# Skip term and sum of live and dead states by accumulating transfers, with new orders on all engines

## The chip, the cores and the metric

One core of one Trainium2 chip runs the whole kernel. The metric is the device time of one execution in microseconds. The core has five engines that run their own instruction streams and meet at semaphores: TensorE (PE), VectorE (DVE), ScalarE (ACT), GpSimd (POOL) and SyncE (SP). TensorE's clock has two levels, 1.2 and 2.4 GHz; the profile gives the granted clock as a share of the full one. 16 DMA engines move data for the queues of SP, ACT and POOL.

## What is computed

Token ids (32 sequences of 512) pick rows of 256 from a table. One layer follows: a bidirectional Mamba block on the normed rows, added to them, and then an attention and mixture-of-experts block, added again. The change lies in the Mamba block. For each sequence and each of two directions:

```python
xz = jnp.einsum('bld,ed->ble', x, Win)          # x is the normed row
u, z = jnp.split(xz, 2, axis=-1)
uc = silu(conv4(u) + convb)                     # 512 channels
x_dbl = jnp.einsum('bld,ed->ble', uc, Wx)
dt = softplus(x_dbl[..., :16] @ Wdt.T + bdt)
Bv, Cv = x_dbl[..., 16:48], x_dbl[..., 48:]
# per step, 32 states per channel
h = jnp.exp(dt_t[..., None] * A) * h + (dt_t * u_t)[..., None] * B_t[:, None, :]
y_t = jnp.einsum('bdn,bn->bd', h, C_t)
y = (ys + uc * Dp) * silu(z)
out = jnp.einsum('bld,ed->ble', y, Wout)
```

The two directions are normed, joined and projected once more (Wfuse).

## The kernel before, in words

The kernel has three stages one after the other: the Mamba stage (`mamba_stage`), the attention stage and the expert stage. Only the first is touched. All arithmetic is in float32, with products by Win split in two parts of float32r (three matmuls in place of one).

The Mamba stage works on one sequence and one direction at a time, called slot t = 2 s + d. Tiles hold channels on the 128 partitions, in MD = 4 chunks, and the 512 time steps along the row, so a full tile such as `v`, `y`, `wk`, `tp`, `qq` is 128 x 2048. NP = 2 pairs of chunks are handled in one instruction in many places. Each engine has its own program, written by hand as a loop over sequences with two slots in its body (`slots`), and the order of calls in it is the order of work. Much of the work of slot t + 1 stands between parts of slot t.

The states: for these inputs all but the first of the 32 states decay to nothing within one step, which is tested per slot (`dead_test`, `dead_mask`, from sums that TensorE makes in `dead_sums` and `dead_count`). The first state is the live one; it is scanned by VectorE (`scan`, L861, on `y` = decays and `tp` = inputs) and multiplied by C (`outputs`, L879). The others give the dead part, dt times the sum of B C over those states (`dead_part`, L870, reading `pss`, `dall` and `v`, into `qq`). If the test fails, a loop over the states (`more_states`) adds them into `qq`; it is not entered here.

Before the change, VectorE goes on in `dead_part` with the skip term: `qq = (qq + dp) * uc` (L874, one instruction for each chunk), `sums` adds `tp` and `qq` (L917, one for each pair), and `gate` multiplies by `zs` (L926) into `yz`, which TensorE projects (`out_proj`, L666). Then comes `softplus` for slot t + 1 (L846 and L849 for each pair), `dead_mask` and `softplus_end` (L854), which makes `v` = dt of slot t + 1; then the convolution of slot t + 2 (`conv`, L806, twelve instructions), and so on. `ln_stats` (L782, L786) and `xt_low` (L793) stand once in two slots.

GpSimd: `scan_inputs` makes `wk = v * uc` (L326) and `tp = wk * B` (L330) for four chunks, once `v` is ready; `gather` copies ids and issues four indirect loads (L278, L281); `ln_scale` (L289 to L294) makes scale and shift of the first norm; `add_rows` issues the transfer that accumulates a finished slot's rows `fb` into DRAM (L319); `row_scale` makes the root for the inner norm (L301); `keep_residual` makes the rows `h0c` (L308).

ScalarE: `uc_silu`, `z_silu`, `xd_copy`, `ln_apply`, `v_copy`, the parts of the softplus, `finish`, `last_tap_and_bias` (first operation on the next `uc`), `project_copies` (fo and sq from the output projection), `decays` (L476), and two loads of its function table.

TensorE: `in_proj` (half 1 is z, half 0 is the next u; L618), `fusion` (L688), `x_dbl` (L627), `dt_proj` (L635), `row_squares` (L677), `turn_x` (transposes, L603), `dead_sums` (L642), `dead_count` (L649), `state_sum` (L658), `out_proj` (L666).

SP: `broadcast` stores the rows B and C of a slot (`bc`) and loads them back over all partitions (`bb`, L203, 512 KB), once `xd` is there; `store_residual` writes `h0c` (L208, 512 KB) once in two slots.

## Time and profile before

| | us |
|---|---|
| median of 3 runs | 4105.2 (4103.22 to 4106.66) |
| the profiled execution | 4104.26 |
| its span, first to last instruction | 4102.7 |

| engine | busy us | share of the span |
|---|---|---|
| PE, matmul | 3861.7 | 94% |
| PE, weight load | 2880.4 | 70% |
| DVE | 3597.1 | 88% |
| ACT | 2803.0 | 68% |
| POOL | 2360.9 | 58% |

The mean granted TensorE clock is 0.918. The Mamba stage ends at about 2424 us. Busy time of TensorE is modelled, as matmuls are pipelined, so a busy TensorE is not one at its peak. Idle time of an engine counts only where it is on the path that sets the end. In a timeline, a start minus the start before it is the time that a step really takes, since the busy times of neighbours overlap a little.

### The profile page before, as it was taken

The page shows a single profiled execution, that of the slowest core. Times are in us where ns is not written, and L with a number is a line of the kernel's source. Part 1 is how long each engine was busy: PE and PEld are TensorE (multiplying, and loading weights), DVE is VectorE, ACT ScalarE, POOL GpSimd, SP SyncE. Part 2 cuts the span into 40 slices and gives each one's busy share as a digit, 9 for nine tenths or more (in the row PEclk, how much of TensorE's full clock was granted, in tenths as well). Part 3 has the DMA queues.
Part 4 walks back from the last instruction along what each step waited for, and adds up shares of the span by engine and source line. Part 5 has one row for each costly group of instructions (what it writes and reads, how often), then busy time and mean ns, then how long its engine had stood idle before and what let it go on. Part 6 is the DMA issues. An engine that isn't in the chain of part 4 may idle for free. (4 is left out here: it accounts for less than half of the span.)

```text
span 4102.7 us, 69921 instructions
## 1 busy us (share of the span) xinstructions
PE 3861.7 (94%) x19212; PEld 2880.4 (70%) x19213; DVE 3597.1 (88%) x6830; ACT 2803.0 (68%) x4602; POOL 2360.9 (58%) x2013
## 2 busy tenths in 40 slices
PE   6999999999999999999999969999999699999998
PEld 4666666666666666666666637777777588888887
DVE  7999999999999999999999948998998566666665
ACT  5777777777777777777777847777776345444444
POOL 2555545555455554555655566777777455555555
PEclk8898989898888888888988879999999799999999
DMA  2221222222222212222112222222222455555555
GB/s 73 46 49 35 53 45 51 49 39 49 45 52 47 44 46 43 55 45 50 43 40 55 45 54 78 95 95 91 90 98 80 137 95 94 90 102 95 85 94 86
DMA packets 198462, 272.58 MB, mean 66 GB/s; under 512 B 23377, under 2 KB 143058, under 8 KB 198354
## 3 DMA queue, kind: packets, MB, share of 16 engines
q0 software_dynamic: 94432, 130.60, 17.8%
q1 hardware_dynamic: 100480, 138.48, 12.0%
q10 hardware_dynamic: 3442, 2.21, 0.2%
q8 instruction: 50, 0.82, 0.1%
q14 instruction: 58, 0.48, 0.0%
HBM read 121.07 MB, written 150.14 MB: 66 GB/s over the span
## 5 line engine op out<-in xcount | busy, mean ns | idle before, releaser
L618 PE MATMUL pj<-xt,win 128*128 128x512 f32 x3144 | 934.7, 458 | 49.4 <-DVE xt L793 27.1
L618 PEld LDWEIGHTS pj<-xt,win 128*128 128x128 f32 x3144 | 684.5, 221 | 275.4 <-issue 53.1
L2011 POOL DMA_INDIRECT out<-e_y,e_to x272 | 473.5, 1741 | 365.7 <-ACT e_y L2117 305.3
L806 DVE SCALAR_TENSOR_TENSOR uc<-pj,convw,uc 128x511 f32<-128x511 f32 (+2 forms) x780 | 516.8, 728 | 5.4 <-ACT uc L411 5.4
L326 POOL TENSOR_TENSOR wk<-v,uc 128x512 f32<-128x512 f32 x260 | 347.5, 1336 | 281.2 <-DVE v L854 280.4
L301 POOL TENSOR_TENSOR r<-r,neg_half 128x4 f32<-128x4 f32 x64 | 76.1, 1189 | 667.1 <-ACT r L387 667.1
L666 PE MATMUL po<-yz,wout 128*128 128x512 f32 x1024 | 456.6, 599 | 0.0
L2062 PE MATMUL e_p<-e_w,e_a 128*128 128x256 f32 x3264 | 416.0, 284 | 0.7 <-DVE e_a L2172 0.7
L2062 PEld LDWEIGHTS e_p<-e_w,e_a 128*128 128x128 f32 x3264 | 393.7, 188 | 10.8 <-DVE e_a L2172 1.7
L2050 PE MATMUL e_p<-e_xt,e_w 128*128 128x512 f32 x1632 | 395.5, 398 | 4.5 <-DVE e_xt L2164 2.4
L666 PEld LDWEIGHTS po<-yz,wout 128*128 128x128 f32 x1024 | 189.3, 190 | 262.9 <-issue 262.9
L330 POOL TENSOR_TENSOR tp<-wk,bb 128x512 f32<-128x512 f32 x260 | 343.3, 1321 | 30.5 <-POOL wk L326 19.8
L2050 PEld LDWEIGHTS e_p<-e_xt,e_w 128*128 128x128 f32 x1632 | 303.5, 189 | 75.5 <-issue 6.3
L2170 DVE CAST e_a<-e_af 128x512 fp32r<-128x512 f32 x272 | 118.2, 434 | 250.6 <-ACT e_af L2110 246.4
L1283 POOL DMA_INDIRECT expert_in<-a_xs,a_idx x256 | 252.7, 987 | 97.6 <-issue 88.4
L861 DVE TENSOR_TENSOR_SCAN tp<-y,tp 128x512 f32<-128x512 f32 x256 | 291.7, 1197 | 0.0
L2110 ACT ACTIVATE e_af<-e_p 128x512 f32<-128x512 f32 x272 | 162.2, 599 | 189.5 <-PE e_p L2050 187.9
L484 ACT ACTIVATE fo<-po 128x512 f32<-128x512 f32 x128 | 76.6, 598 | 300.0 <-PE po L666 300.0
L2117 ACT ACTIVATE e_y<-e_p,e_share 128x256 f32<-128x256 f32 x272 | 114.3, 471 | 240.9 <-PE e_p L2062 240.9
L874 DVE SCALAR_TENSOR_TENSOR qq<-qq,dp,uc 128x512 f32<-128x512 f32 x256 | 260.5, 1075 | 0.0
L281 POOL DMA_INDIRECT g<-in_table,idc x136 | 213.7, 1572 | 60.0 <-issue 32.6
L627 PE MATMUL px<-uc,wx 128*112 128x512 f32 x520 | 234.0, 592 | 0.0
(243 smaller groups left out, 8806.4 us busy)
## 6 DMA issues: line engine op xcount, KB each, us to landing
e_x<-expert_in SPq DMA_DIRECT2D x138, 260.0 KB, 2.6
bb<-bc SPq DMA_DIRECT2D x65, 512.0 KB, 6.0
h_rows<-fb POOLq DMA_DIRECT2D x64, 512.0 KB, 7.2
h_rows<-h0c SPq DMA_DIRECT2D x32, 512.0 KB, 6.0
a_h<-h_rows SPq DMA_DIRECT2D x128, 128.0 KB
out<-a_bs SPq DMA_DIRECT2D x128, 128.0 KB
bc<-xd SPq DMA_DIRECT2D x65, 128.0 KB, 2.3
e_w1s<-in_moe_w POOLq DMA_DIRECT2D x9, 512.0 KB, 5.2
```

Of the source, the lines that this page charges most:

```text
L326: pool.tensor_tensor(wk[:, m, :], v[:, m, :], uc[d][:, m, :], ALU.mult).then_inc(S["dtu_ok"], 1)
L330: pool.tensor_tensor(tp[:, m, :], wk[:, m, :], bb[d][:, 0, :], ALU.mult).then_inc(S["tp_ok"], 1)
L618: i = mm(pj[m][:], win[d][wp][:, k, c:c + P], xt[xp][:, k, :], start=(k == 0 and n == 0), stop=(k == KD - 1 and n == 2))
L627: i = mm(px[0:NXR, :], wx[d][:, m, :], uc[d][:, m, :], start=(m == 0), stop=(m == MD - 1))
L666: i = mm(po[k][:], wout[d][:, m, k * P:(k + 1) * P], yz[:, m, :], start=(m == 0), stop=(m == MD - 1))
L806: stt(uc[d][:, m, to], pj[m][:, of], convw[d][:, m, tap:tap + 1], uc[d][:, m, to], ALU.mult, ALU.add).then_inc(S["cv"], 1)
L861: nc.vector.tensor_tensor_scan(tp[:, m, step], y[:, m, step], tp[:, m, step], 0.0, ALU.mult, ALU.add).then_inc(S["h_ok"], 1)
L874: stt(qq[:, m, :], qq[:, m, :], dp[d][:, m:m + 1], uc[d][:, m, :], ALU.add, ALU.mult).then_inc(S["q2_ok"], 1)
L1283: pool.indirect_dma_start(out=xd_dram, out_offset=bass.IndirectOffsetOnAxis(ap=idx[:, k, j:j + 1].bitcast(U32), axis=0), in_=xs[c % SENDS] ...
L2011: pool.indirect_dma_start(out=out, out_offset=bass.IndirectOffsetOnAxis(ap=to[n][:, j:j + 1].bitcast(U32), axis=0), in_=y[n][:, j, :], in_ ...
L2050: o = mm(p1[m][:], w1[i][wp][:, k, m * P:(m + 1) * P], xt[xp][:, k, :], start=(k == 0 and s == 0), stop=(k == KD - 1 and s == 2))
L2062: o = mm(p2[n][:, j, :], a[ap][:, m, (n * HT + j) * P:(n * HT + j + 1) * P], w2[i][wp][:, m, :], start=(m == 0 and s == 0), stop=(m == MF ...
```

## The change

- VectorE's L874 and L917 are gone. `dead_part` reads `wk` (= dt times uc) in place of `v`, so `qq` is already multiplied by `uc`.
- The skip term: ScalarE scales `uc` by `dp` in place (`skip`, four instructions), and GpSimd issues two transfers from `uc` to `qq` that add on arrival (`add_input`, semaphore `mix`), SBUF to SBUF, 512 KB each.
- The sum: GpSimd issues two transfers from `qq` to `tp` that add on arrival (`add_states`, `summed`), 512 KB each. They wait for `outputs` and for VectorE to have passed `more_states`, which itself waits for `mix`. `gate` waits for both.
- `scan_inputs` makes four `wk` first and then four `tp`, in one piece, once a slot, with the wait for `bb` between them.
- The gather and the first norm (`ln_stats`, `ln_scale`, `ln_apply`) move: the norm of sequence s + 2 is done in slot 2 s + 1, and the gather stands in the slots with d = 0.
- ScalarE: `project_copies` moves from `back` into the next `front`, split in two, between SiLUs and the skips. `last_tap_and_bias` waits for `mix`.
- TensorE: `x_dbl`, `fusion`, `out_proj` and the u projection are split and interleaved; `dead_sums` comes behind the first half of the u projection.
- VectorE: half of `softplus` stands ahead of `gate`, half behind it.

```diff
@@ gpsimd
-            def scan_inputs(t, d, tiles=range(MD)):
-                pool.wait_ge(S["bcast"], 16 * (t + 1))
-                for m in tiles:
-                    pool.wait_ge(S["dt_ok"], t + 1)
-                    pool.tensor_tensor(wk[:, m, :], v[:, m, :], uc[d][:, m, :], ALU.mult).then_inc(S["dtu_ok"], 1)
+            def scan_inputs(t, d):
+                pool.wait_ge(S["dt_ok"], t + 1)
+                for m in range(MD):
+                    pool.tensor_tensor(wk[:, m, :], v[:, m, :], uc[d][:, m, :], ALU.mult).then_inc(S["dtu_ok"], 1)
                 pool.wait_ge(S["bcast"], 16 * (t + 1))
+                for m in range(MD):
                     pool.wait_ge(S["dtu_ok"], MD * t + m + 1)
...
+            def add_input(t, d):
+                for h in range(NP):
+                    mm = slice(2 * h, 2 * h + 2)
+                    wait_apart(pool, S["q_ok"], NP * t + h + 1)
+                    wait_apart(pool, S["du_ok"], MD * t + 2 * h + 2)
+                    pool.wait_ge(S["c_tab"], 1)
+                    pool.dma_start(qq[:, mm, :].rearrange("p m n -> p (m n)"),
+                                   uc[d][:, mm, :].rearrange("p m n -> p (m n)"), accum_op=ALU.add
+                                   ).then_inc(S["mix"], 16)
+            def add_states(t):
+                wait_apart(pool, S["hc_ok"], t + 1)
+                wait_apart(pool, S["ms_ok"], t + 1)
+                pool.wait_ge(S["c_tab"], 1)
+                for h in range(NP):
+                    mm = slice(2 * h, 2 * h + 2)
+                    pool.dma_start(tp[:, mm, :].rearrange("p m n -> p (m n)"),
+                                   qq[:, mm, :].rearrange("p m n -> p (m n)"), accum_op=ALU.add
+                                   ).then_inc(S["summed"], 16)
@@ gpsimd, slots
-                    if d == 0:
-                        ln_scale(s + 1)
+                    add_input(t, d)
                     if not first:
                         add_rows(t - 2, d, s - 1)
+                    add_states(t)
+                    if d == 0:
+                        keep_residual(s + 1)
+                    else:
+                        ln_scale(s + 2)
                     if not (first and d == 0):
                         row_scale(t - 1)
                     if d == 0:
-                        scan_inputs(t + 1, 1, range(2))
-                        keep_residual(s + 1)
-                        scan_inputs(t + 1, 1, range(2, MD))
-                    else:
-                        pool.wait_ge(S["gt_ok"], 2 * t + 4)
                         gather(s + 2)
-                        scan_inputs(t + 1, 0)
+                    scan_inputs(t + 1, 1 - d)
@@ scalar
-                        act.wait_ge(S["q2_ok"], MD * (t - 2) + m + 1)
+                        act.wait_ge(S["mix"], 16 * NP * (t - 1))
...
+            def skip(t, d, tiles):
+                for m in tiles:
+                    act.wait_ge(S["dtu_ok"], MD * t + m + 1)
+                    act.activation(uc[d][:, m, :], uc[d][:, m, :], ACT.Copy, scale=dp[d][:, m:m + 1]
+                                   ).then_inc(S["du_ok"], 1)
...
+            def front(t, d, copies):
                 uc_silu(t, d, range(2))
+                if copies:
+                    project_copies(t - 2, range(1))
+                if not (isinstance(t, int) and t == 0):
+                    skip(t - 1, 1 - d, range(2))
                 z_silu(t, d, range(2))
                 uc_silu(t, d, range(2, MD))
+                if not (isinstance(t, int) and t == 0):
+                    skip(t - 1, 1 - d, range(2, MD))
+                if copies:
+                    project_copies(t - 2, range(1, KD))
+                z_silu(t, d, range(2, MD))
                 xd_copy(t, d)
@@ tensor, front
                 in_proj(t, d, 1, range(2))
+                x_dbl(t, d, range(2))
+                in_proj(t, d, 1, range(2, MD))
+                x_dbl(t, d, range(2, MD))
                 if back > 1:
-                    fusion(t - 2, d)
-                x_dbl(t, d)
-                in_proj(t, d, 1, range(2, MD))
+                    fusion(t - 2, d, (0,))
                 dt_proj(t, d)
-                if back > 1:
-                    row_squares(t - 2)
                 if turn:
                     turn_x(s_next)
+                if back > 1:
+                    fusion(t - 2, d, (1,))
+                    row_squares(t - 2)
...
-                dead_sums(t, d)
-                in_proj(t + 1, 1 - d, 0, range(MD))
+                in_proj(t + 1, 1 - d, 0, range(2))
+                dead_sums(t, d)
+                in_proj(t + 1, 1 - d, 0, range(2, MD))
                 dead_count(t)
+                if back > 0:
+                    out_proj(t - 1, 1 - d, range(1))
                 state_sum(t)
                 if back > 0:
-                    out_proj(t - 1, 1 - d)
+                    out_proj(t - 1, 1 - d, range(1, KD))
@@ vector, dead_part
-                    stt(qq[:, mm, :], over_pair(pss[:]), dall[:], v[:, mm, :], ALU.mult, ALU.mult
+                    dve.wait_ge(S["dtu_ok"], MD * t + 2 * h + 2)
+                    stt(qq[:, mm, :], over_pair(pss[:]), dall[:], wk[:, mm, :], ALU.mult, ALU.mult
                         ).then_inc(S["q_ok"], 1)
-                for m in range(MD):
-                    dve.wait_ge(S["q_ok"], NP * t + m // 2 + 1)
-                    stt(qq[:, m, :], qq[:, m, :], dp[d][:, m:m + 1], uc[d][:, m, :], ALU.add, ALU.mult
-                        ).then_inc(S["q2_ok"], 1)
@@ vector, slots
                     conv(t + 1, 1 - d)
-                    if d == 0:
-                        ln_stats(s + 1)
                     dead_part(t, d)
                     scan(t, d)
                     bc_product(t + 1, 1 - d)
                     outputs(t, d)
+                    dve.wait_ge(S["mix"], 16 * NP * (t + 1))
                     more_states(t, d)
+                    dve.nop().then_inc(S["ms_ok"], 1)
                     if d == 0:
                         xt_low(s + 1)
-                    sums(t)
+                    else:
+                        ln_stats(s + 2)
+                    dead_test(t + 1, 1 - d)
+                    softplus(t + 1, (0,))
                     gate(t, d)
-                    dead_test(t + 1, 1 - d)
-                    softplus(t + 1)
+                    softplus(t + 1, (1,))
                     dead_mask(t + 1, 1 - d)
                     softplus_end(t + 1)
```

## Rows read from the trace of the kernel before

**Rows 1.** Busy time by stretch: us, engines (instructions), granted clock, DMA share, GB/s.
```profile
core 0: us, PE busy (x) PEld busy (x) DVE busy (x) ACT busy (x) POOL busy (x), PEclk, DMA share, GB/s
1000.00:1500.00 500.00, 486.26 (x1750) 329.21 (x1750) 493.54 (x608) 385.35 (x593) 272.48 (x209) 0.88 0.22 45
```

**Rows 2.** Timeline, VectorE, a slot: start, busy us, line, operation, count, idle before.
```profile
1011.94 7.95 DVE L806 SCALAR_TENSOR_TENSOR uc<-pj,convw,uc 128x511 f32<-128x511 f32 x12
...
1049.15 7.95 DVE L806 SCALAR_TENSOR_TENSOR uc<-pj,convw,uc 128x511 f32<-128x511 f32 x12
...
1059.41 4.89 DVE L874 SCALAR_TENSOR_TENSOR qq<-qq,dp,uc 128x512 f32<-128x512 f32 x4
...
1072.56 2.36 DVE L917 TENSOR_TENSOR tp<-tp,qq 128x1024 f32<-128x1024 f32 x2
1074.84 2.35 DVE L926 TENSOR_TENSOR yz<-tp,zs 128x1024 f32<-128x1024 f32 x2
1077.23 0.16 DVE L823 TENSOR_TENSOR dgt<-alb,px 128x4 f32<-128x4 f32 x1
...
1082.30 0.15 DVE L829 TENSOR_REDUCE dct<-px 128x1 f32<-128x4 f32 x1
...
1084.82 7.95 DVE L806 SCALAR_TENSOR_TENSOR uc<-pj,convw,uc 128x511 f32<-128x511 f32 x12
```

**Rows 3.** Timeline, TensorE, the same slot, one turn, and the last slot's row sums.
```profile
1032.68 1.97 PE L603 MATMUL pj<-ident,xn 128*128 128x128 f32 x8
...
1052.56 3.16 PE L618 MATMUL pj<-xt,win 128*128 128x512 f32 x12
...
1067.18 2.53 PE L677 MATMUL pss<-ones,sq 128*128 128x1 f32 x16
1070.26 1.86 PE L642 MATMUL px<-xmax,wdta 16*128 16x1 f32 x8 [0.55 <-DVE xmax L815]
1072.05 7.22 PE L618 MATMUL pj<-xt,win 128*128 128x512 f32 x24
...
2378.65 1.95 PE L677 MATMUL pss<-ones,sq 128*128 128x1 f32 x16
2381.85 1.30 PE L642 MATMUL px<-xmax,wdta 16*128 16x1 f32 x8 [1.26 <-DVE xmax L815]
```

**Rows 4.** Groups of instructions from 1000 to 2000 us, the skip operations.
```profile
L874 DVE SCALAR_TENSOR_TENSOR qq<-qq,dp,uc 128x512 f32<-128x512 f32 x108 | 109.5, 1071 | 0.0
```

**Rows 5.** Timeline, ScalarE, in the same slot.
```profile
1059.86 1.15 ACT L424 ACTIVATE uc<-uc 128x512 f32<-128x512 f32 x2
1062.72 0.60 ACT L430 ACTIVATE xd<-px 112x512 f32<-112x512 f32 x1 [1.72 <-PE px L627]
```

**Rows 6.** Timeline, GpSimd: gather, first product, first row behind the products.
```profile
1005.01 0.89 POOL L278 COPY idc<-ids 128x4 int32 x1 [0.94 <-DVE dgt L825]
...
1014.11 1.29 POOL L326 TENSOR_TENSOR wk<-v,uc 128x512 f32<-128x512 f32 x1
...
1024.82 0.51 POOL L289 TENSOR_SCALAR r<-mv 128x4 f32<-128x4 f32 x1
```

**Rows 7.** Timeline, GpSimd, an accumulating transfer issued alone at the stage's end.
```profile
2409.00 1.43 POOL L319 DMA_DIRECT2D h_rows<-fb  x1
```

**Rows 8.** Busy time by half microseconds behind that issue, columns as in rows 1.
```profile
2411.00:2411.50 0.50, 0.00 (x0) 0.00 (x0) 0.00 (x0) 0.00 (x0) 0.50 (x1) 0.50 1.13 63
...
2413.00:2413.50 0.50, 0.00 (x0) 0.00 (x0) 0.00 (x0) 0.12 (x1) 0.00 (x0) 0.50 1.22 197
...
2414.00:2414.50 0.50, 0.00 (x0) 0.00 (x0) 0.00 (x0) 0.00 (x0) 0.00 (x0) 0.50 0.80 123
```

**Rows 9.** DMA issues from 70 to 95 us, bb alone: count, size, us to landing.
```profile
bb<-bc SPq DMA_DIRECT2D x1, 512.0 KB, 4.7
```

**Rows 10.** Landing of fb's transfers: five beside bb (1000 to 1200 us), two alone (2400 to 2420).
```profile
DMA to landing us min/median/max: 5.8/8.3/8.4
...
DMA to landing us min/median/max: 5.8/5.9/6.0
```

**Rows 11.** Half a microsecond with bb and the residual's store: us, granted clock, DMA share, GB/s.
```profile
123.50:124.00 0.50, 0.50 1.06 377
```

More of the change, by code:

```diff
@@ L145, in mamba_stage @@
           u_ps a_ok z_ps z_ok uc_ok xd_ps xd_ok bc_ok bcast xd_st dt_ps v_ok vc_ok y_ok l_ok w_ok g_ok
-          d0_ok dt_ok dtu_ok tp_ok da_ok h_ok hc_ok q_ok q2_ok yv_ok yz_ok xm_ok qd_ps gt_ok ct_ok cnt_ps
+          d0_ok dt_ok dtu_ok tp_ok da_ok h_ok hc_ok q_ok du_ok mix ms_ok summed yz_ok xm_ok qd_ps gt_ok ct_ok cnt_ps
           fl_ok s_ps o_ps fo_ok sq_ok ss_ps rv_ok rr_ok f_ps fin_ok h1_st acc gt2 e_bc e_da e_tp e_h e_hc e_y""".split()
@@ L476, in decays, with project_copies @@
                     act.activation(y[:, m, :], v[:, m, :], ACT.Exp, scale=amat[d][:, m, 0:1]).then_inc(S["da_ok"], 1)
-            def project_copies(t):
-                for k in range(KD):
+            def skip(t, d, tiles):
[3 more added lines that the diff above has]
+                                   ).then_inc(S["du_ok"], 1)
+            def project_copies(t, parts):
+                for k in parts:
                     act.wait_ge(S["o_ps"], KD * t + k + 1)
@@ L541, in _ @@
             last_tap_and_bias(0, 0, range(MD))
-            front(0, 0)
+            front(0, 0, False)
             scan_weights()
@@ L549, in _ @@
             softplus_log(0)
-            back(0, 0, False)
+            back(0, 0, 1)
             def slots(s, first):
@@ L554, in slots @@
                     t = 2 * s + d
-                    front(t + 1, 1 - d, s + 1 if d == 0 else None)
+                    front(t + 1, 1 - d, not (first and d == 0))
                     more_states(t, d)
@@ L571, in slots @@
                         finish(t - 1, 1 - d)
-                    back(t + 1, 1 - d, True)
+                    back(t + 1, 1 - d, s + 2 if d == 1 else None)
             slots(0, True)
@@ L576, in _ @@
                 slots(s, False)
+            project_copies(2 * NSEQ - 1, range(KD))
             row_var(2 * NSEQ - 1)
@@ L620, in in_proj, with x_dbl @@
                     i.then_inc(S[ps], 1)
-            def x_dbl(t, d):
+            def x_dbl(t, d, tiles):
                 if not (isinstance(t, int) and t == 0):
                     pe.wait_ge(S["fl_ok"], 3 * t)
-                for m in range(MD):
+                for m in tiles:
                     pe.wait_ge(S["uc_ok"], MD * t + m + 1)
                     i = mm(px[0:NXR, :], wx[d][:, m, :], uc[d][:, m, :], start=(m == 0), stop=(m == MD - 1))
-                i.then_inc(S["xd_ps"], 1)
+                if MD - 1 in tiles:
+                    i.then_inc(S["xd_ps"], 1)
             def dt_proj(t, d):
@@ L658, in state_sum, with out_proj @@
                 mm(pss[:], smask0[:], bcp[:], start=True, stop=True).then_inc(S["s_ps"], 1)
-            def out_proj(t, d):
-                for k in range(KD):
+            def out_proj(t, d, parts):
+                for k in parts:
                     if k == 0 and not (isinstance(t, int) and t == 0):
@@ L679, in row_squares, with fusion @@
                 i.then_inc(S["ss_ps"], 1)
-            def fusion(t, d):
+            def fusion(t, d, halves=range(2)):
                 pe.wait_ge(S["fo_ok"], KD * (t + 1))
                 pe.wait_ge(S["sq_ok"], KD * (t + 1))
-                for h in range(2):
+                for h in halves:
                     for jj in range(2):
@@ L838, in over_pair, with softplus @@
                 return row.unsqueeze(1).to_broadcast([P, 2, SEQ])
-            def softplus(t):
-                for h, mm in pairs():
+            def softplus(t, halves=range(NP)):
+                for h in halves:
+                    mm = slice(2 * h, 2 * h + 2)
                     dve.wait_ge(S["w_ok"], NP * t + h + 1)
@@ L910, in more_states @@
                     dve.nop()
-            def sums(t):
-                for h, mm in pairs():
-                    dve.wait_ge(S["hc_ok"], t + 1)
-                    dve.wait_ge(S["q2_ok"], MD * t + 2 * h + 2)
-                    tt(tp[:, mm, :], tp[:, mm, :], qq[:, mm, :], ALU.add).then_inc(S["yv_ok"], 1)
             def gate(t, d):
```

20 lines of the change are left out of this document (8 added, 12 removed).

## The prediction

> **What bounds the kernel now.** I read the stretches by stage first, then one slot of the scan stage engine by engine. The scan stage consists of 64 slots, one for each sequence and direction. In it VectorE is busy 493.5 of 500 us and TensorE 486.3 at a mean granted clock of 0.88, ScalarE 385, GpSimd 272; the DMA engines 22% [rows 1]. Two engines look full. VectorE's timeline decides: from one convolution to the next no row has idle time, so a slot is the plain sum of its instructions, 35.7 us from 1049.15 to 1084.82; the slot before it, which also carries the statistics of the norm and the low part of x, is 37.2 us from 1011.94 [rows 2]. The mean is 36.4. TensorE is full only by name: it waits for VectorE now and then (0.55 us ahead of L642), and its rows are stretched where the clock falls behind the projection of dt and the squares (1.8 us for the row sums of L642 that take 1.3 elsewhere) [rows 3]. The attention and expert stages are not touched, so everything happens in the 64 slots.
>
> **What VectorE gives up.** Per slot the four skip operations of L874, 1.01 us each, are 4.1 us [rows 4], and the two additions of L917 2.3 us [rows 2]: 6.4 us. Only nops are added. VectorE's own sum falls to 30.0 us. If nothing else came late, this would be 410 us; I don't expect it, for the removed work comes back as a wait.
>
> **What the other engines get.** ScalarE gets four scalings of 128x512 per slot, bounded by its SiLU rows, 1.15 us for two: 2.3 us [rows 5]. It has 23% idle, 1.7 us of it right ahead of the copy of x_dbl, and the projection's copies (2.2 us, priced at four such rows) move from in front of the decays to in between. The copy of x_dbl, which starts at +13.6 now [rows 5], stays there within a microsecond. I cost this at nothing; without that cover it would be 2.3 us. GpSimd gets four more DMA issues of 1.4 us [rows 7], 5.6 us per slot. It has 46% idle, but its order matters: the issues stand behind the eight products of scan_inputs, 10.7 us from 1014.11 to 1024.82, and ahead of the gather, 9.1 us from 1005.01 to 1014.11 [rows 6]. In the slots with a gather it will be through at about 20 (issue of `summed`) + 2.9 + 3.5 (residual and root, an allowance) + 9.1 = 35.5, just in time for the next products; in a slot of 34 it would cost 1.5 us. The first norm moved up takes no instruction away, and no row of VectorE waits for it: nothing.
>
> **The new chain.** Counted from v ready (the convolution starts):
> 1. GpSimd's eight products end at 10.7 [rows 6]; only then are the two `mix` transfers issued (qq and the scaled uc are ready at about 10 to 11).
> 2. From issue to the first bytes are 2.0 us: issued at 2409.0, engines busy from 2411.0 [rows 7, 8]. Data start at 12.7.
> 3. VectorE reaches its new wait for `mix` at +18.6 (1072.56 less 1049.15, less the 4.8 us of L874 in that slot [rows 2]). Behind this wait are queued the norm work, dead test, softplus and gate; GpSimd's add_states waits for it too, so `summed` is issued at about 20, and gate waits for both of its halves.
> 4. No row shows an accumulating transfer on the chip. The nearest is the accumulation of 512 KB into DRAM, alone at the stage's end: all engines busy from 2411.0 to 2414.5, 3.5 us, with a slow start (63 GB/s) and then 197 GB/s, at which 524 KB take 2.65 us; landed at 5.9 us from the issue, 0.4 behind its data, another 0.2 until it is seen [rows 7, 8, 10]. The lower end is 1.4 us, the rate of 377 GB/s that a plain store reaches beside another transfer [rows 11]; the upper end is 3.5 us, the slow start included. I take the steady 2.65: here too two operands are read for one that is written, and in those rows it is the engines that are full (1.22), while the slow start may be DRAM's.
> 5. All transfers share the same engines. Between the first data and the end of `summed` lie two mix and two summed, the rows of fb (issued between them on the same queue, 2.65), bb, which lands after 4.7 us when alone [rows 9], 3.2 of it data if 1.5 is start and end, and in every second slot the residual's store (1.4 at 377 GB/s, 0.7 as a mean). That they add up rather than overlap: fb lands after 8.3 us where bb runs beside it, against 5.9 alone [rows 10]. Sum: 4 x 2.65 + 2.65 + 3.2 + 0.7 = 17.15 us, from 12.7 to 29.85; landed and seen at 30.45.
> 6. Then gate 2.4, second half of the softplus 2.4, mask and softplus_end 2.5 [rows 2]: 7.3. The slot becomes 37.75 us, 1.33 more than now.
>
> 64 x 1.33 = 85 us, less 5 for fb, which is missing in the first two slots: +80 on the 4104.3 us of the profiled execution (span 4102.7, 0.9 under the median): 4184 us.
>
> On step 4 the Trainium skill speaks the other way. Its page "DMA: Bandwidth & Descriptors", § Anatomy of one DMA, fits a GpSimd-issued transfer as 2.0 us plus bytes by 436 GB/s: 3.2 us for 512 KB, against the 5.9 us of the row. By the page `summed` would land 4.4 us after its issue, hidden behind VectorE's own work, and the result would be that of rival 1.
>
> **Rival 1, the transfers are hidden and TensorE at full clock sets the slot (faster).** The dead test then waits longest: its row sums now stand behind both halves of the fusion, the squares and half of the next projection. The first z projection starts at 3.4; from there to L618 at 1072.05 are 19.5 us, 18.9 without the wait; at full clock the squares are 1.95 instead of 2.5 and the row sums 1.3 instead of 1.8, 17.9; half of the u projection, 3.0 like that of z, is now ahead [rows 3]: 24.3 us, and 26.0 with the transposes (1.7 to 1.9) in every second slot. Behind it: dead test 0.3, half a softplus 2.4, and step 6: 34.3 and 36.0, mean 35.15. 64 x 1.27 = 81 us faster: 4023. For it: the new order breaks up the light stretch behind which the clock falls. Against it: TensorE would wait some 3 us for the gate in front of the output projection. It needs transfers of 2.0 us each; break-even with now is at 2.3 us each (gate at 29.1).
>
> **Rival 2, hidden transfers, but TensorE at its present clock (little change).** The same chain with the rows as they are and 3.5 us for the half projection: 25.9 and 27.8, the slot 35.9 and 37.8, mean 36.85: +27 us, 4131. With part of the slow stretch gone it ends within 8 us of now.
>
> **Rival 3, each on-chip accumulation needs the whole 3.5 us (much slower).** Fb too: 21.4 us of transfers, the slot 42.0: 4460. With the slow start once per pair 18.95 us, 39.55: 4304. GpSimd, held by the later `mix`, then also delays the gather and the next products. It takes over from about 2.9 us each.
>
> **Chances.** Forecast 0.45, rival 1 0.28, rival 2 0.12, rival 3 0.15. A measurement of this kernel can tell about 0.2% (8 us) from no change. Faster 0.31 (rival 1, the edges of rival 2 and of the forecast), same 0.09, slower 0.60. The range reaches down to rival 1 and up to rival 3 with one slow start per pair: 4025 to 4305. As both signs hold weight: the forecast's own range is 4120 to 4240.
>
> **What would show each step.** L874 and L917 are gone and VectorE is busy about 30 us of a slot; if not, the first step is wrong. The gate has idle time ahead of it, some us long, ended by a DMA into tp; if the idle stands ahead of the dead test instead, ended by TensorE's row sums, rival 1 or 2 holds, and the granted clock tells which. Of a pair of transfers the second lands 2.65 us after the first; 3.5 or more is rival 3, 2.0 rival 1. The DMA engines are busy about half of a slot, where now it is 22%. The products of scan_inputs start right behind softplus_end; where GpSimd comes more than 1 us late, I have mispriced its queue, and the slot grows by it. The prediction falls if 512 KB are accumulated on the chip in 2.3 us or less, or if fb and bb slip in beside the others at no cost.

## The result, and the profile after

The changed kernel takes 4246.9 us (median of 4 runs, 4244.2 to 4249.1), the kernel before 4104.9 (4 runs, 4103.2 to 4106.7): a ratio of 1.0346 [1.0328, 1.0364]. It is slower by 142 us; 4184 was forecast, in a range of 4025 to 4305. The forecast's own range, 4120 to 4240, is missed by 7 us.

The profiled execution has a span of 4246.1 us, at a mean granted clock of 0.946. The scan stage now runs from 73.3 to 2540.1 us: 64 slots of 38.54 us, where they took 36.4. That is 136 us; the work ahead of it is 7.4 us longer, the rest is as it was. Busy time by stretch, the same one and the same columns as in [rows 1]:

```profile
1000.00:1500.00 500.00, 439.95 (x1671) 278.08 (x1670) 387.53 (x492) 393.18 (x610) 270.72 (x248) 0.94 0.50 99
```

VectorE lost 106 of its 493.5 us, and the DMA engines went from 0.22 to 0.50. No engine is full any more: in a slot of 38.5 us VectorE is busy for 29.9. Where it stands idle is told by its timeline, which answers to [rows 2]; the brackets give the idle time ahead of a row and what ended it:

```profile
1000.10 7.95 DVE L848 SCALAR_TENSOR_TENSOR uc<-pj,convw,uc 128x511 f32<-128x511 f32 x12
...
1016.70 2.29 DVE L919 TENSOR_TENSOR tp<-tp,bb 128x2048 f32<-128x2048 f32 x1
1021.23 1.29 DVE L835 TENSOR_TENSOR xt<-pj,xt 128x512 fp32r<-128x512 f32 x2 [2.24 <-ACT xt L424]
1026.62 0.16 DVE L865 TENSOR_TENSOR dgt<-alb,px 128x4 f32<-128x4 f32 x1 [4.10 <-PE px L680]
1031.59 2.36 DVE L959 TENSOR_TENSOR yz<-tp,zs 128x1024 f32<-128x1024 f32 x2 [2.21 <-DMA tp<-qq]
1038.78 7.95 DVE L848 SCALAR_TENSOR_TENSOR uc<-pj,convw,uc 128x511 f32<-128x511 f32 x12
...
1059.64 1.41 DVE L824 BATCH_NORM_STATS2 stats<-g 128x6 f32<-128x256 f32 x4 [2.31 <-issue]
1062.58 0.16 DVE L865 TENSOR_TENSOR dgt<-alb,px 128x4 f32<-128x4 f32 x1 [1.04 <-PE px L680]
1070.96 2.36 DVE L959 TENSOR_TENSOR yz<-tp,zs 128x1024 f32<-128x1024 f32 x2 [5.59 <-DMA tp<-qq]
```

Three stretches of idle time stand in a slot, one behind the other. The first, behind L919, stands at the new wait for `mix`. The releaser that the trace names for it, xt, had been ready for long, and in the next slot none is named. It is not the transfer either: the second `mix` is issued at 1011.77 and lands 6.9 us later, at 1018.67, while L919 still runs (to 1018.99). What fills the idle time stands behind the wait in VectorE's program. `more_states` reads the flag `live` into a register and branches on it, and VectorE's sequencer can begin that only when the wait is over. The landing, the reading of the flag in this slot (count, duration in ns, start), and the same reading in g1 below, where the wait no longer stands in front of it:

```profile
qq<-uc POOLq DMA_DIRECT2D x1, 512.0 KB, 6.9
```
```profile
L925 DVEq TENSOR_LOAD <-live x1: 894/894/894, 1018.9 to 1018.9; - x1
L991 DVEq EVENT_SEMAPHORE  x1: 21/21/21, 1020.4 to 1020.4; - x1
```
```profile
L914 DVEq TENSOR_LOAD <-live x1: 1645/1645/1645, 1011.1 to 1011.1; - x1
```

L991 is the nop that frees `add_states`. In g1 the reading starts ahead of the same product (1012.20 there), and in the kernel before at 1069.0, ahead of L879 at 1070.23; both are over by the time that the product ends, and no idle time follows. From 400 to 2300 us the second `mix` of the changed kernel lands between 0.6 us ahead of the end of L919 and 0.5 behind it (49 slots, median 0.3 ahead), and the idle time is 1.5 to 2.4 us. So `mix` is hardly late; what costs is the place of its wait.

Then the dead test waits for TensorE's row sums, and last the gate waits for `summed`, the transfer into tp. The sums of these waits from 400 to 2300 us (49 slots; total, times, longest):

```profile
PE po L704 <- DVE yz L959: 219.4, 49, 7.5
DVE yz L959 <- DMA tp<-qq: 169.3, 49, 6.5
DVE dgt L865 <- PE px L680: 149.4, 50, 5.7
DVE stats L824 <- issue: 49.8, 25, 2.4
DVE xt L835 <- ACT xt L424: 49.2, 25, 2.2
```

The last two are the idle time behind L919, each in every second slot. The first is what TensorE has of it: its output projection waits for the gate. GpSimd's timeline shows the transfers being issued, and the same stretch of the DMA issues how long they take to land (count, size, median us):

```profile
1000.25 4.99 POOL L325 TENSOR_TENSOR wk<-v,uc 128x512 f32<-128x512 f32 x4 [14.01 <-DVE v L897]
...
1010.16 0.88 POOL L340 DMA_DIRECT2D qq<-uc  x1
1011.77 0.86 POOL L340 DMA_DIRECT2D qq<-uc  x1 [0.72 <-ACT uc L505]
1012.87 1.31 POOL L319 DMA_DIRECT2D h_rows<-fb  x1 [0.25 <-issue]
1021.04 1.77 POOL L351 DMA_DIRECT2D tp<-qq  x2 [6.86 <-DVEq L991]
```
```profile
tp<-qq POOLq DMA_DIRECT2D x100, 512.0 KB, 8.4
qq<-uc POOLq DMA_DIRECT2D x98, 512.0 KB, 5.7
h_rows<-fb POOLq DMA_DIRECT2D x49, 512.0 KB, 9.3
```

`summed` is issued at 1021.04, 20.9 us behind the start of the slot, and seen by the gate at 1031.59, 10.6 us later; in the next slot at 1060.05 and 1070.96. The rows of fb, issued between `mix` and `summed`, land after 9.3 us, where the row before had a median of 7.6 over the same stretch.

The size of one transfer shows at the first slot, where `mix` is issued with nothing else under way (83.33 us). Busy time by half and whole microseconds there, columns as in [rows 1], then one microsecond of the slot shown above; and the landing of that first transfer:

```profile
84.50:85.00 0.50, 0.50 (x4) 0.42 (x3) 0.50 (x2) 0.50 (x1) 0.00 (x0) 1.00 0.68 131
85.00:86.00 1.00, 1.00 (x6) 0.84 (x5) 1.00 (x2) 0.71 (x2) 0.22 (x1) 1.00 1.01 197
...
1021.00:1022.00 1.00, 1.00 (x12) 1.00 (x11) 0.77 (x2) 1.00 (x3) 0.96 (x2) 1.00 0.09 21
```
```profile
qq<-uc POOLq DMA_DIRECT2D x1, 512.0 KB, 4.6
```

The engines are full at 197 GB/s, the same rate as that into DRAM [rows 8], and 524 KB take 2.65 us at that rate, about 84.6 to 87.3, without the slow start. The data begin 1.3 us behind the issue, where it was 2.0 in [rows 7, 8].

### The profile page after: what moved, and what is told of

It is laid out like the page before. It is cut to its first block and busy times, and to the rows that moved or that the text cites. A ratio compares the mean times of both kernels' runs of the same rounds, so it can differ in the third digit from the quotient of the medians.

```text
span 4246.1 us, 70504 instructions
## 1 busy us (share of the span) xinstructions
PE 3775.8 (89%) x19212; PEld 2721.3 (64%) x19213; DVE 3207.0 (76%) x6454; ACT 2947.6 (69%) x4862; POOL 2428.6 (57%) x2273
## 3 DMA queue, kind: packets, MB, share of 16 engines
q1 hardware_dynamic: 100480, 138.48, 11.3%
## 5 line engine op out<-in xcount | busy, mean ns | idle before, releaser
L655 PE MATMUL pj<-xt,win 128*128 128x512 f32 x3144 | 836.0, 415 | 31.7 <-DVE uc L848 20.4
L704 PE MATMUL po<-yz,wout 128*128 128x512 f32 x1024 | 585.7, 725 | 282.6 <-DVE yz L959 282.6
L655 PEld LDWEIGHTS pj<-xt,win 128*128 128x128 f32 x3144 | 587.1, 190 | 217.8 <-issue 55.2
L325 POOL TENSOR_TENSOR wk<-v,uc 128x512 f32<-128x512 f32 x260 | 324.8, 1280 | 593.0 <-DVE v L897 593.0
L704 PEld LDWEIGHTS po<-yz,wout 128*128 128x128 f32 x1024 | 226.5, 233 | 588.3 <-issue 304.3
L499 ACT ACTIVATE y<-v,amat 128x512 f32<-128x512 f32 x260 | 166.5, 711 | 404.5 <-DVE v L897 404.5
L351 POOL DMA_DIRECT2D tp<-qq x128 | 113.0, 1048 | 468.3 <-DVEq L991 461.1
L331 POOL TENSOR_TENSOR tp<-wk,bb 128x512 f32<-128x512 f32 x260 | 328.0, 1296 | 0.0
L959 DVE TENSOR_TENSOR yz<-tp,zs 128x1024 f32<-128x1024 f32 x128 | 151.3, 1223 | 217.1 <-DMA tp<-qq 217.1
L726 PE MATMUL po<-wfus,fo 128*128 128x256 f32 x1024 | 245.2, 382 | 1.3 <-ACT sq L515 1.3
## 6 DMA issues: line engine op xcount, KB each, us to landing
h_rows<-h0c SPq DMA_DIRECT2D x32, 512.0 KB, 10.7
```

The source lines that it names most:

```text
L325: pool.tensor_tensor(wk[:, m, :], v[:, m, :], uc[d][:, m, :], ALU.mult).then_inc(S["dtu_ok"], 1)
L331: pool.tensor_tensor(tp[:, m, :], wk[:, m, :], bb[d][:, 0, :], ALU.mult).then_inc(S["tp_ok"], 1)
L655: i = mm(pj[m][:], win[d][wp][:, k, c:c + P], xt[xp][:, k, :], start=(k == 0 and n == 0), stop=(k == KD - 1 and n == 2))
L704: i = mm(po[k][:], wout[d][:, m, k * P:(k + 1) * P], yz[:, m, :], start=(m == 0), stop=(m == MD - 1))
L726: i = mm(po[h][:, jj * DM:(jj + 1) * DM], fo[:, k, j * P:(j + 1) * P], wfus[d][:, k, :], start=(k == 0), stop=(k == KD - 1))
```

## The experiments

**Theory 1.** `summed` lands late because it is issued late and then queues behind the rows of fb, and the gate waits. **Theory 2.** The transfers are beside the point: the new orders make TensorE's row sums late, or open light stretches in which its clock falls. The times are the median of each kernel with its ratio to the kernel before on the same chip; where nothing else is said, the edit is one of the changed kernel.

**e1: the rows of fb behind `summed`** in GpSimd's program; nothing is left out.

```diff
                     add_input(t, d)
-                    if not first:
-                        add_rows(t - 2, d, s - 1)
                     add_states(t)
+                    if not first:
+                        add_rows(t - 2, d, s - 1)
```

> The rows of fb are issued behind the two summed transfers instead of ahead of them; nothing else. Theory T1 (the summed transfers land late because mix, fb, bc, bb and the residual share the engines with them): summed is freed of fb's 2.65 us of data and mix of part of it; the gate comes 2.2 us earlier in the slots with d = 0 (then TensorE's row sums are next) and about 2.6 us earlier in the others: 64 x 2.4 = 154 us less than the 4247 us of the changed kernel, some 4095. Rival T2 (the new orders on TensorE are what costs, the gate's wait is only what is left over): at most 20 us less, 4227 or above. If fb, now issued later, only delays the next transfers: no gain, and the wait shows up at mix.

Measured: 4110.9, ratio 1.001 [1.0, 1.0019]. One line moved gives back 136 us. Its waits, in the same stretch:

```profile
DVE dgt L865 <- PE px L680: 172.3, 52, 4.1
DVE yz L959 <- DMA tp<-qq: 87.9, 36, 4.3
```

The wait for `summed` halves, and the wait for the row sums now carries the most. In its timeline the slot with the statistics (d = 1, from 986.36) issues `summed` at +19.8 and sees it at +29.8, where the changed kernel has +21.3 and +32.2; the slot with d = 0 (from 1023.37) has +19.2 and +28.2 in place of +20.9 and +31.5. More than half of that is the earlier issue: `mix` lands sooner, so that more of the flag's reading falls under L919 (the idle time behind it is 0.9 and 1.3 us, not 2.3). The rest is `summed` itself, and SyncE's timeline shows why. The slot with d = 0 in the changed kernel (from 1000.10), then in e1 (from 1023.37):

```profile
1015.32 0.49 SPq L201 DMA_DIRECT2D bc<-xd  x1
1021.91 0.39 SPq L203 DMA_DIRECT2D bb<-bc  x1
```
```profile
1037.30 0.50 SPq L201 DMA_DIRECT2D bc<-xd  x1
1041.20 0.38 SPq L203 DMA_DIRECT2D bb<-bc  x1
```

The rows of fb do not stand in front of `summed` itself, as theory 1 has it: when `summed` is issued in the changed kernel, the DMA engines are nearly idle (0.09 from 1021 to 1022). Issued at +12.8, they share the engines with `mix` and with the small store of B and C. That store lands later, so the load of bb is issued at +21.8 in place of +17.8 and runs beside `summed`; in e1 it fills the gap ahead of it. The store of the residual lands after 5.5 us instead of 10.8. No run moves bb by itself.

**e6: the rows of fb not transferred at all**, in the place where the change has them. The rows of the scan's result are left out of h_rows, so that only the scan stage can be compared.

```diff
-                pool.dma_start(dst, fb[d][:], accum_op=ALU.add).then_inc(S["acc"], 16)
+                pool.nop().then_inc(S["acc"], 16)
```

> The changed kernel without the transfer that adds fb's rows into DRAM (left out, so the attention and expert stages work on other rows; only the scan stage is to be compared, 2467 us for its 64 slots in the changed kernel). If the bytes are what costs, it gains more than the kernel with fb issued last, which keeps the bytes (about 2330 us in its scan stage); if the place in the queue is what costs, both are within 15 us.

Measured in one run: a scan stage from 73.5 to 2397.4 us, 2324 us; in e1 it is 2329 (73.5 to 2402.5), in the changed kernel 2467. Behind `summed` the 512 KB cost 5 us at most, and 138 us more ahead of it. It is the place that costs, not the bytes.

**e2: `summed` replaced by VectorE's additions**, ahead of the dead test; `mix` stays a transfer. sums(t) is that of the kernel before, two additions of 128x1024, tp = tp + qq; the issue of `summed` is gone from GpSimd.

```diff
-                    add_states(t)
@@ vector, slots
+                    sums(t)
                     dead_test(t + 1, 1 - d)
@@ vector, gate
-                    dve.wait_ge(S["summed"], 16 * NP * (t + 1))
+                    dve.wait_ge(S["yv_ok"], NP * t + h + 1)
```

> The summed transfers are gone; VectorE adds qq to tp itself (two instructions, 2.3 us per slot) ahead of the dead test, where it idles anyway. The mix transfers stay. T1: the gate no longer waits for a transfer; slots of 36.5 (d = 0, TensorE's row sums) and about 35 (d = 1), mean 35.7 against 38.5: 180 us less, some 4065, below the kernel before (4105). T2: TensorE's order holds the slot at 38 or so: 4210 or above, the idle time stays ahead of the dead test.

Measured: 4073.7, ratio 0.9919 [0.9902, 0.9935]. 2.3 us of work more on VectorE in each slot, 147 us in all, and the kernel is 173 us faster than the changed one. The remaining waits:

```profile
DVE dgt L853 <- PE px L668: 63.2, 26, 3.4
DVE stats L812 <- issue: 62.7, 27, 2.4
```

The second is the idle time at the wait for `mix` in each second slot, where `mix` lands up to 0.45 us behind the end of the product; the rest of each 2.3 us is the reading of the flag. So of the two kinds of transfer `mix` pays and `summed` does not: `mix` takes 4.1 us per slot off VectorE, starts early and has some 9 us until it is waited for (e3, which has neither, is 171 us above e2); `summed` takes 2.3 us off, takes 8 us or more, and VectorE has only the norm's work, the dead test and half of a softplus to fill them, 4 to 5 us.

**e3: the new orders alone.** No transfer on the chip is left: VectorE does the skip term (four of 128x512) and the sum, at the places where the changed kernel has them, with the norm moved up and all the new orders kept.

```diff
-                    add_input(t, d)
-                    add_states(t)
@@ vector, dead_part
+                for m in range(MD):
+                    stt(qq[:, m, :], uc[d][:, m, :], dp[d][:, m:m + 1], qq[:, m, :], ALU.mult, ALU.add
+                        ).then_inc(S["q2_ok"], 1)
@@ vector, slots
+                    sums(t)
                     dead_test(t + 1, 1 - d)
```

> No transfer adds on the chip: VectorE does skip term and sum itself as before the change, ScalarE scales nothing, all new orders are kept. T1: the orders alone cost little, VectorE's sum of 36.4 us plus what it idles for the row sums (0 to 1.5 us): 4105 to 4200, and the gate has no wait for a DMA. T2: the orders are the cost: 4230 or above.

Measured: 4244.6, ratio 1.0338 [1.0321, 1.0356]. The orders without the transfers cost as much as the whole change. Here theory 2 holds. VectorE, and TensorE in the same slot:

```profile
1006.06 6.06 DVE L890 SCALAR_TENSOR_TENSOR qq<-uc,dp,qq 128x512 f32<-128x512 f32 x4
...
1020.37 1.29 DVE L807 TENSOR_TENSOR xt<-pj,xt 128x512 fp32r<-128x512 f32 x2
1028.60 0.16 DVE L837 TENSOR_TENSOR dgt<-alb,px 128x4 f32<-128x4 f32 x1 [4.67 <-PE px L652]
```
```profile
1021.72 5.49 PE L627 MATMUL pj<-xt,win 128*128 128x512 f32 x12 [4.06 <-DVE xt L807]
```
```profile
1021.72:1027.20 5.48, 5.48 (x13) 3.87 (x13) 2.21 (x2) 3.89 (x7) 4.04 (x4) 0.50 0.13 34
```

TensorE now has half of the next projection ahead of the row sums. That half needs the low part of x, which VectorE makes late because it still has the skip terms to do, and these take 6.06 us beside GpSimd's copy of the residual (1006.78 to 1009.57). TensorE stands idle for 4.06 us. Behind that its granted clock is 0.50, the lower level (second row, columns as in [rows 1]), and the 12 matmuls take 5.49 us where [rows 3] has 3.16; so the dead test waits 4.67 us for the row sums. That is both halves of theory 2. The order was made for a VectorE that has less to do.

**e4: the row sums ahead of the second half of the fusion** on TensorE, the transfers as in the change.

```diff
                 if turn:
                     turn_x(s_next)
+                dead_sums(t, d)
                 if back > 1:
                     fusion(t - 2, d, (1,))
...
                 in_proj(t + 1, 1 - d, 0, range(2))
-                dead_sums(t, d)
```

> Only the place of TensorE's row sums is changed: ahead of the second half of the fusion, no longer behind half of the u projection, about 7 us earlier. T1: the idle time ahead of the dead test goes (4.1 and 1.0 us), but the gate waits for summed as before and takes it over: within 15 us of 4247. T2: the slots with d = 0 get up to 4 us, the others 1 us shorter: 4090 to 4170.

Measured: 4243.8, ratio 1.0334 [1.0317, 1.0351]: nothing gained. The wait for the row sums (149.4 us) is gone, and three things stand in its place, in the same stretch: the wait for the transfer (169.3 before it), a new one for ScalarE's logarithm, and the second instruction of the dead test (L868), which is now booked with 82.1 us, 1.64 each, where it had 8.2:

```profile
DVE yz L960 <- DMA tp<-qq: 181.5, 50, 6.0
DVE wk L890 <- ACT lg L494: 64.2, 42, 2.9
```

`summed` is issued and lands as before, so in the changed kernel the row sums are not what sets the slot: `summed` is.

**e5: both edits**, VectorE's sums of e2 and the early row sums of e4.

> As the kernel with the sum on VectorE, and TensorE's row sums ahead of the second half of the fusion. In that kernel VectorE still idles 63 us in 1900 ahead of the dead test and 63 us ahead of the statistics (the mix transfer). T1: the first goes, and ScalarE's logarithm or TensorE is next: 4040 to 4074. T2: no smaller than 4074 less 64 x 1.2 = 77 us, 3997, if TensorE's order is what holds it.

Measured: 4060.8, ratio 0.9894 [0.9877, 0.991]. The same edit that is worth nothing behind `summed` is worth 13 us once `summed` is gone. What is left: 56.5 us for ScalarE's logarithm, 55.8 at the wait for `mix`.

**f1: from the kernel before, `mix` alone.** The old orders, with ScalarE's scaling and the transfers of qq and uc added, and the issue at the head of GpSimd's slot. `scan_inputs` is in one piece as in the change, so GpSimd's copy of the residual, which stood between two groups of products, stands behind them.

```diff
+                    add_input(t, d)
                     if d == 0:
                         ln_scale(s + 1)
@@ vector, dead_part
-                for m in range(MD):
-                    stt(qq[:, m, :], qq[:, m, :], dp[d][:, m:m + 1], uc[d][:, m, :], ALU.add, ALU.mult
@@ vector, sums
+                    dve.wait_ge(S["mix"], 16 * NP * (t + 1))
```

> The orders of the kernel before, with the skip term by ScalarE's scaling and the mix transfers alone (scan_inputs makes its four wk first, dead_part reads wk); the sum stays on VectorE, which waits for mix there. T1 (a transfer costs what its reader waits; mix has a reader only 19 to 20 us into the slot): VectorE's sum falls by 4.1 us to 32.3, mix lands at about 20, 0 to 2 us late, and TensorE's old chain of about 35 us sets the slot: some 35.2 us, 64 x 1.2 = 77 us under the kernel before: about 4028, 4000 to 4070. Rival T3 (whatever VectorE gives up comes back as a wait for TensorE or the transfer): within 8 us of 4105.

Measured: 4176.7, ratio 1.0173 [1.0156, 1.019]. A miss: the transfer that pays in e2 costs 71 us here. One part of the cause stands in each second slot, on three engines; between these two rows ScalarE makes xn, from 1060.31:

```profile
1057.94 2.33 POOL L294 TENSOR_TENSOR shift<-nmean,rstd 128x4 f32<-128x4 f32 x1
```
```profile
1067.58 1.29 DVE L816 TENSOR_TENSOR xt<-pj,xt 128x512 fp32r<-128x512 f32 x2 [7.36 <-ACT xt L413]
```

The chain of the norm (statistics, scale, shift, ScalarE's xn, turn, xt) starts and ends in the same slot. VectorE, lighter by 4.1 us, comes to the end of it sooner, and the issue of `mix`, put ahead of the scale, makes the chain later. The other part stands in the other slots, the scan beside the copy that was moved:

```profile
1014.18 6.59 DVE L884 TENSOR_TENSOR_SCAN tp<-y,tp 128x512 f32<-128x512 f32 x4
```
```profile
1013.96 2.38 POOL L308 TENSOR_TENSOR h0c<-g,cvec 128x1024 f32 x1
```

In the slots without the copy the scan takes 4.56 us. Over 32 pairs these 2.0 us come to some 65, so f1 prices `mix` and the moved copy together.

**f2: from the kernel before, all four transfers**, with the old orders.

> The orders of the kernel before with all four transfers of the change. T1: summed is issued at about 21 us into the slot as in the changed kernel and lands 10 us later; behind the gate now stands the whole softplus, 9.9 us in place of 7.2: slots of 41 to 42 us, 4380 to 4460. The new orders then are worth 150 to 200 us to the transfers, though alone they cost 139. Rival T2 (the new orders cost by themselves, the transfers nothing): 4105 to 4130.

Measured: 4603.4, ratio 1.1214 [1.1196, 1.1233], above what was expected. The gate stands ahead of the dead test and the softplus in the old order, so nothing fills the wait for `summed`. It is also issued later than the 21 us that were put: 23.8 us behind the start of this slot (1013.12, from 989.31), since the scan takes 6.61 us here too and `mix` is waited for:

```profile
1022.76 2.36 DVE L951 TENSOR_TENSOR yz<-tp,zs 128x1024 f32<-128x1024 f32 x2 [12.83 <-DMA tp<-qq]
```

Now the change can be laid out in a square: old orders without transfers 4105, new orders without 4245, old orders with transfers 4603, new orders with 4247. The orders cost 140 us by themselves and save 356 with the transfers. Neither part has a price of its own. Both kernels with the old orders and transfers carry the moved copy.

**f3: f1 with the scale of the norm ahead of the issue of `mix`** in GpSimd's program.

```diff
-                    add_input(t, d)
                     if d == 0:
                         ln_scale(s + 1)
+                    add_input(t, d)
```

> The old orders with the mix transfers alone (4176.7), but in GpSimd's program the scaling of the norm stands ahead of the issue of mix instead of behind it. Theory: the wait of VectorE for ScalarE's xt (148 us in 20 slots' worth of windows, 7.4 us each) came from that place in GpSimd's program, since the issue waits for the dead part and held the norm. Then the wait goes and 32 x 4.5 to 32 x 6 us are won: 3985 to 4035. Rival: GpSimd is simply late with its products (scan stretched from 4.6 to 6.6 us) and the chain through the squares stays: 4100 to 4175.

Measured: 4140.0, ratio 1.0085 [1.0068, 1.0102]. 37 us come back, not 140 to 190. The time lies in the range of the rival, and its sign is there as well: in the slot with the copy the scan still takes 6.61 us (1001.49), 4.56 in the other.

```profile
DVE xt L816 <- ACT xt L413: 116.8, 25, 5.0
DVE tp L937 <- DMA qq<-uc: 42.9, 34, 2.6
```

The wait for xt is 4.7 us per norm (116.8 by 25), where f1 had 5.9 (148.0 by 25). What is left is near the 4.1 us by which VectorE comes sooner, so the place of `mix` was the smaller part. A norm done a slot ahead does not hold the lighter VectorE, and that is what "first norm moved up" does: in e2, which has it, the same wait is 6.7 us in all.

**g1: e5 with the wait for `mix` at the additions.** Once VectorE makes the sum, nothing ahead of the sum reads qq but the branch for further states, which has its own wait.

```diff
                     outputs(t, d)
-                    dve.wait_ge(S["mix"], 16 * NP * (t + 1))
                     more_states(t, d)
-                    dve.nop().then_inc(S["ms_ok"], 1)
@@ vector, sums
+                dve.wait_ge(S["mix"], 16 * NP * (t + 1))
```

> The version with the mix transfers kept, the sum on VectorE and the row sums early (4060.8) still had VectorE wait for mix in every second slot ahead of the statistics of the norm: 55.8 us in 27 waits over 1900 us, 2.1 us each. Here that wait stands directly ahead of the two additions that read qq, so that the norm's statistics (about 1.9 us) fill it. If mix is the last thing there, 32 x 1.9 = 60 us are won: 3995 to 4015. If TensorE's chain (row sums) or ScalarE's logarithm is as late, the wait only moves to them: 4045 to 4061, with longer waits at dgt or wk.

Measured: 4041.1, ratio 0.9847 [0.9831, 0.9864]. The idle time at `mix` is gone: the flag is now read under the product, and the statistics cover the little by which `mix` is late. But only 20 us of the 60 show; two thirds come back as a wait for the logarithm, which reads `DVE wk L878 <- ACT lg L482: 97.0, 54, 2.6` where e5 had 56.5. Neither case as written: in between.

**g2: g1 with GpSimd's copy of the residual between the two groups of products** of each second slot, where it ran behind the issues.

```diff
@@ gpsimd, scan_inputs
+                if keep is not None:
+                    keep_residual(keep)
                 pool.wait_ge(S["bcast"], 16 * (t + 1))
@@ gpsimd, slots
-                    if d == 0:
-                        keep_residual(s + 1)
-                    scan_inputs(t + 1, 1 - d)
+                    scan_inputs(t + 1, 1 - d, s + 2 if d == 1 else None)
```

> The fastest version (4041.1) with GpSimd's copy of the residual moved out of VectorE's scan. There the copy (2.9 us) runs from 1006.8 beside the scan of 1004.02, which takes 6.7 us against 4.55 in the slot without it (one scan 3.4 us against 1.19). Here it stands between the two groups of products of every second slot, beside the convolution, as before the change, where neither was stretched (convolution 7.95, copy 2.4). Theory: the two engines hinder each other for these forms, so 32 x 2.2 = 70 us are won if nothing else comes late: 3965 to 3985. Rival: the products and with them mix come 2.5 us later, and VectorE waits for mix instead: 4020 to 4045.

Measured: 3985.1, ratio 0.9702 [0.9686, 0.9718]: the size that was expected, and not for the reason given alone. VectorE's scan and GpSimd's copy in g1:

```profile
1004.02 6.74 DVE L893 TENSOR_TENSOR_SCAN tp<-y,tp 128x512 f32<-128x512 f32 x4
```
```profile
1006.77 2.89 POOL L308 TENSOR_TENSOR h0c<-g,cvec 128x1024 f32 x1
```
In g2, the scan, the copy and the products behind it, and the sums of VectorE's waits:

```profile
1051.39 6.47 DVE L893 TENSOR_TENSOR_SCAN tp<-y,tp 128x512 f32<-128x512 f32 x4
```
```profile
1046.24 2.39 POOL L308 TENSOR_TENSOR h0c<-g,cvec 128x1024 f32 x1
1048.59 5.96 POOL L333 TENSOR_TENSOR tp<-wk,bb 128x512 f32<-128x512 f32 x4
```
```profile
DVE wk L878 <- ACT lg L482: 35.8, 31, 3.0
DVE tp L946 <- DMA qq<-uc: 18.7, 26, 0.9
```

The copy is free now (2.39 us beside the convolution), but the products that follow it slide into the scan and stretch it in its place: 6.47 us, against 6.7 to 7.4 in g1. That is worth 0.3 to 0.9 us per pair of slots, while a pair became shorter by about 1.75 (56 us over 32 pairs). The rest is the wait for the logarithm, down from 97.0 to 35.8 us in the same stretch, less the 18.7 that `mix` takes back; the mean granted clock went from 0.95 to 0.97. Why ScalarE is sooner there was not separated from that.

## Why the prediction came out as it did

**What VectorE gives up.** Right: 30.0 us of work in a slot were forecast, 29.9 are measured (387.5 of 500 us, in slots of 38.54).

**What the other engines get.** ScalarE's four scalings take 2.7 us, not 2.3, and the copy of x_dbl is at +14.5 and +12.8 in the two slots, where it was at +13.6; cost nothing, as put. An issue on GpSimd takes 0.88 us, not 1.4, so that the whole of it is 3.5 us a slot, not 5.6, and it is through the gather at +33.5 (35.5 was forecast); the products start right behind v (1000.25). "The first norm moved up: nothing" was wrong as a judgement on its role. No wait in the kernel before depended on it, but f1 and f3 show that with a lighter VectorE the norm becomes one, and that this part is what removes it.

**The chain.** (1) Products end and `mix` is issued at +10.1; forecast 10.7. (2) First data 1.3 us behind the issue; forecast 2.0. (3) VectorE was to meet `mix` at +18.6, with the transfer landed. It comes there at +18.9 (L919 ends at 1018.99), and `mix` has landed at +18.6: right. What was too small is the step behind it. `summed` was to be issued at about 20, 1.4 us later; it is issued at +20.9, and at +21.3 in the next slot. The forecast counted VectorE's arrival at the wait and left out the reading of the flag behind it, which the wait keeps from running ahead. (4) 2.65 us of data per transfer: right, by the half-microsecond rows. Of a pair of `summed` the second lands 2.5 and 3.0 us after the first (medians of the slots with d = 0 and d = 1, 400 to 2300 us), though it can be 5 where bb lies beside it. The upper end of 3.5 (rival 3) is out, and so is the 2.0 of rival 1. From the Trainium skill's page "DMA: Bandwidth & Descriptors", § Anatomy of one DMA, the estimate was 3.2 us for 512 KB issued from GpSimd; here one alone on the chip takes 4.6. The fixed part agrees, 4.6 less 2.65 being 1.95 us against 2.0; the rate does not, for an accumulating transfer. (5) All share the same engines: near in its result, 31.5 and 32.2 us against 30.45, but not in the sum, and in part by luck. I strung the transfers from the first data of `mix` on, 17.15 us without a gap. In the slot shown the engines are busy from 1011.4 to 1021.0 and from 1022.3 to 1031.6 (mean shares 1.05 and 0.95), 18.9 us, and nearly idle for 1.3 between (0.07), as `summed` is not issued until +20.9. The first block is two `mix`, fb and the 128 KB store of B and C, which I had not counted: 9.6 us, 7.95 forecast. That is 3 us too little altogether, and the data starting 1.4 us earlier than forecast (+11.3, not +12.7) hides about half of it. Seen from `summed`: issued at +20.9, plus 10.6 to 10.9 for two transfers with the load of bb, and in the other slot the store of the residual, beside them. (6) From the landing to the next slot 7.2 us; forecast 7.3.

In this pair the slot is 39.0 us, all of the difference from 37.75 being the later landing of `summed` (31.85 against 30.45). Over all 64 slots the mean is 38.54, and 37.67 was forecast with the 5 us for the first rows of fb taken off: 64 x 0.87 = 56 us too little. With the 7.4 us of the work ahead of the stage, which I had put at nothing, that is the 63 us between 4184 and 4247. Two terms were mis-sized: in step 3 the time from VectorE's arrival to the issue of `summed`, 1.4 us where it is 2.0 and 2.7 in the two slots, and in step 5 the length of the chain, with a gap in it and a store that was left out.

**The mechanism** was the one forecast: the gate idle behind a DMA into tp in 49 of 49 slots, and e1, e2, e4 and e6 separate it. What I didn't see is what this says of one line: the rows of fb, counted as one of seven terms (2.65), cost 2.1 us a slot by their place (138 us over 64 slots, e1 and e6), about all of the loss.

**The rivals.** Rival 1 and 2 had the dead test wait longest, for the row sums; that wait is there (149 us, 3.0 each), but it stands ahead of the wait for `summed` in the same program and costs nothing (e4). It sets the time only where the transfers don't: in e3, 4.67 us, and in e1. The granted clock rose from 0.88 to 0.94, the way that rival 1 has it, and it brought nothing, since TensorE waits for the gate (219 us).

## What to carry to other kernels

Work moved from a full engine to a transfer pays where its result is needed late: `mix` gains, since 9 to 12 us lie between its issue and its reader; `summed`, needed after 4 to 5 us of other work and landing after 8 to 10, loses more than the 2.3 us it takes away. Among transfers that share the engines, the one that somebody waits for goes first: one line moved was worth 136 us here. A new order and the moved work have to be judged together, as here the orders alone cost as much as both, and the transfers alone three and a half times that. And a wait belongs directly ahead of the instruction that reads, since everything behind it in the program waits too, even the reading of a flag (g1).

## What the runs showed of the hardware

- An accumulating transfer of 512 KB on the chip, alone, lands in 4.6 us: 1.3 to the first data, 2.65 of data at 197 GB/s, the rest is its end. Into DRAM it was 5.9 [rows 10] with a slow start [rows 8]. Its issue holds GpSimd for 0.88 us.
- A small store suffers most in such company: the 128 KB of B and C that SyncE stores land after 6.6 us (median of 49) in the changed kernel, 4.3 in e1 and 2.3 before the change; the store of the residual after 10.8, 5.5 and 6.3.
- VectorE and GpSimd hinder each other for some forms. Four scans take 4.55 us alone and 6.5 to 7.4 beside a GpSimd product or copy; in g1 the single scan that meets the copy takes 3.4 us where others take 1.19. The four instructions of the skip term in e3 take 6.06 us beside the copy and 2.7 without it. The convolution keeps its 7.95 us beside GpSimd's products (1000.10 and 1000.25).
- To read a flag into a register and branch on it takes VectorE's sequencer 1.7 us in the slot shown (from the landing at 1018.67 to 1020.4). It is hidden where it can begin under a running instruction, and shows in full behind a wait.
